# Two bias copies moved up VectorE's order, and two sums of gated tiles moved from GpSimd to VectorE

### Which function is being tuned?

```python
gate_scores = softmax(einsum('btd,ed->bte', x, Wg))
topk_val, topk_idx = top_k(gate_scores, 2)           # E = 8 experts
topk_val = topk_val / (topk_val.sum(-1, keepdims=True) + 1e-9)
comb = (one_hot(topk_idx, E) * topk_val[..., None]).sum(-2)
for e in range(E):
    h = einsum('btd,hd->bth', x, W1[e]) + b1[e]      # 512 columns
    a, b = split(h, 2, axis=-1)
    g = a * sigmoid(b)                               # 256 columns
    out = out + (einsum('bth,dh->btd', g, Wo) + bo) * comb[..., e:e + 1]
return x + gb * out
```

### What does the change do?

VectorE's copy for unit 12 moves from behind gate 9 to behind gate 8, and its copy for unit 15 from behind gate 12 to behind gate 10. GpSimd's chains skip expert 4: VectorE adds the gated tiles of experts 4 and 5 (`pair`, one sum for each token tile, in the place of expert 5's tile), ahead of gates 12 and 13, and GpSimd adds the pair to `acc` in one sum. So GpSimd has ten sums instead of twelve, and VectorE two more 128x256 sums.

```diff
+PAIR = 5
+    SUMMED = tuple(e for e in range(1, E - 1) if e != PAIR - 1)
@@ GpSimd
-            for e in range(1, E - 1):
+            for step, e in enumerate(SUMMED):
                 for t in range(NT):
-                    pool.wait_ge(S["gm_ready"], e * NT + t + 1)
-                    if e > 1:
-                        pool.wait_ge(S["acc_step"], (e - 2) * NT + t + 1)
-                    before = gm[:, 0, t] if e == 1 else acc[:, t]
+                    if e == PAIR:
+                        pool.wait_ge(S["pair_ready"], t + 1)
+                    else:
+                        pool.wait_ge(S["gm_ready"], e * NT + t + 1)
+                    if step > 0:
+                        pool.wait_ge(S["acc_step"], (step - 1) * NT + t + 1)
+                    before = gm[:, 0, t] if step == 0 else acc[:, t]
                     nc.gpsimd.tensor_tensor(acc[:, t], before, gm[:, e, t], ALU.add).then_inc(S["acc_step"], 1)
@@ TensorE
-                pe.wait_ge(S["acc_step"], (E - 3) * NT + t + 1)
+                pe.wait_ge(S["acc_step"], (len(SUMMED) - 1) * NT + t + 1)
@@ VectorE
+            def pair(t):
+
+                dve.wait_ge(S["gm_ready"], PAIR * NT + t + 1)
+                nc.vector.tensor_tensor(gm[:, PAIR, t], gm[:, PAIR - 1, t], gm[:, PAIR, t],
+                                        ALU.add).then_inc(S["pair_ready"], 1)
...
-            for n in range(SLOTS, 2 * SLOTS):
+            for n in range(SLOTS, SLOTS + 3):
                 gate(n)
-                if n == 2 * SLOTS - 3:
-                    dve.wait_ge(S["b1_wide_in"], 16)
-                    dve.wait_ge(S["gm_ready"], SLOTS + 1)
-                    bias_by_dve(2 * SLOTS)
+            dve.wait_ge(S["b1_wide_in"], 16)
+            dve.wait_ge(S["gm_ready"], SLOTS + 1)
+            bias_by_dve(2 * SLOTS)
+            for n in range(SLOTS + 3, SLOTS + 5):
+                gate(n)
+            dve.wait_ge(S["gm_ready"], SLOTS + 4)
+            bias_by_dve(2 * SLOTS + 3)
+            gate(2 * SLOTS - 1)
             after_noted()
             noted(nc.vector.scalar_tensor_tensor(out=two[:], in0=total[:], scalar=TOPK_EPS, in1=kept_sum[:],
                                                  op0=ALU.mult, op1=ALU.add))
+            pair(0)
             gate(2 * SLOTS)
-            dve.wait_ge(S["gm_ready"], 10)
-            bias_by_dve(2 * SLOTS + 3)
             after_noted()
             noted(nc.vector.reciprocal(inv[:], two[:]))
+            pair(1)
             gate(2 * SLOTS + 1)
```

More of the change, by code:

```diff
@@ L175, in adaln_attention_moe @@
             b1_sel_in b1_wide_in bias_by_act bias_by_dve sel_ready b1_rounded b1_ready w1_rounded low_by_pool low_by_dve
-            rows_zeroed hidden_done sig_ready gm_ready acc_step acc_turned acc_t_ready last_turned all_t_ready out_mm
+            rows_zeroed hidden_done sig_ready gm_ready acc_step pair_ready acc_turned acc_t_ready last_turned all_t_ready out_mm
             out_ready""".split()
```

### What did one profiled run look like?

How to read it: one execution, slowest core, us unless ns; L and a number is a source line. 1 busy time by engine, 2 the same in 40 slices (tenths; PEclk the granted TensorE clock), 3 DMA queues, 4 the chain that set the end, 5 groups by cost and what they waited for, 6 DMA issues and landing times.

```text
span 73.7 us, 1428 instructions; the slowest of 8 cores (70.2 to 73.7 us)
## 1 busy us (share of the span) xinstructions
PE 66.3 (90%) x439; PEld 58.3 (79%) x439; DVE 43.1 (58%) x160; ACT 36.1 (49%) x113; POOL 40.1 (54%) x75
## 2 busy tenths in 40 slices
PE   4999918999999999999999999979979999978870
PEld 4986707999999999999999999859848888655450
DVE  2062614045447674762965568891846997699960
ACT  1638400425936638475474835604050789974500
POOL 7333760024382993897499199200398049998300
PEclk9999996599999999999999999999999999999998
DMA  0858989999998999997875100000000000000002
GB/s 2 230 101 176 194 201 261 260 306 372 303 296 266 277 304 349 286 298 255 187 181 153 36 0 0 0 0 9 0 0 4 0 0 0 0 0 0 0 0 71
DMA packets 5737, 9.91 MB, mean 134 GB/s; under 512 B 849, under 2 KB 2257, under 8 KB 5730
## 3 DMA queue, kind: packets, MB, share of 16 engines
q1 hardware_dynamic: 5442, 9.63, 47.0%
q10 hardware_dynamic: 288, 0.20, 0.8%
HBM read 9.69 MB, written 0.13 MB: 133 GB/s over the span
## 4 chain that ended last, share of the span: by engine, by line
PE 64%; DMA 10%; DVE 8%; ACT 7%; SPq 4%; issue 3%; POOL 1%; DVEq 0%
PE bank L333 62%; DMA ident_sb<-consts 10%; ACT bank L672 3%; ACT sig L665 3%; DVE gm L882 2%; DVE bank L888 2%; DVE x_bo L947 1%; POOL rstd L240 1%; PE bank L516 1%; DVE x L845 1%; PE bank L553 1%; SPq L202 1%; SPq L188 1%; SPq L200 1%; SPq L195 1%
## 5 line engine op out<-in xcount | busy, mean ns | idle before, releaser
L727 DVE SCALAR_TENSOR_TENSOR k<-bkv_sb,bank 128x128 f32<-128x128 f32 x12 | 3.5, 289 | 12.9 <-PE bank L333 12.8
L284 POOL TENSOR_SCALAR gq_bias<-one_g,bq_left 128x128 f32<-128x128 f32 x9 | 5.4, 604 | 9.5 <-ACT bq_left_mean L611 9.5
L621 ACT ACTIVATE s<-bank 128x128 f32<-128x128 f32 x12 | 3.3, 278 | 12.4 <-PE bank L333 12.4
L333 PE MATMUL bank<-w_sb,tu 128*128 128x128 f32 x48 | 8.1, 285 | 0.1
L287 POOL TENSOR_SCALAR u_bias<-one_g,beta 128x128 f32<-128x128 f32 x10 | 8.0, 795 | 0.0
L882 DVE SCALAR_TENSOR_TENSOR gm<-bank,kept,sig 128x256 f32<-128x256 f32 x16 | 7.2, 478 | 1.3 <-ACT sig L665 1.1
L603 ACT ACTIVATE w_ahead<-bank 128x256 f32<-128x256 f32 x11 | 4.2, 384 | 6.9 <-PE bank L333 6.9
L333 PEld LDWEIGHTS bank<-w_sb,tu 128*128 128x128 f32 x48 | 7.0, 200 | 0.5 <-DVE tu L716 0.2
L665 ACT ACTIVATE sig<-bank 128x256 f32<-128x256 f32 x16 | 6.0, 382 | 2.7 <-PE bank L333 2.7
L333 PE MATMUL bank<-w_sb 128*128 128x256 f32 x22 | 7.3, 419 | 0.0
L333 PE MATMUL bank<-w_hi,h_hi 128*128 128x512 f32 x16 | 6.6, 414 | 0.8 <-DVE bank L888 0.7
(11 more groups left out here) (162 smaller groups left out, 172.9 us busy)
## 6 DMA issues: line engine op xcount, KB each, us to landing
w_sb<-w_layer SPq DMA_DIRECT2D x11, 320.0 KB, 12.0
w_sb<-w_t SPq DMA_DIRECT2D x8, 256.0 KB, 12.6
w_sb<-b_sel SPq DMA_DIRECT2D x1, 1280.0 KB, 13.2
bkv_sb<-b_kv SPq DMA_DIRECT2D x1, 768.0 KB, 13.0
bkv_sb<-b_kv SPq DMA_DIRECT2D x1, 512.0 KB, 10.2
wmod_sb<-wmod_rest SPq DMA_DIRECT2D x1, 256.0 KB, 13.3
w_sb<-w_layer SPq DMA_DIRECT2D x1, 192.0 KB, 3.9
c_mod_sb<-c_mod ACTq DMA_DIRECT2D x1, 128.5 KB, 3.3
```

Of the source, the lines that this page charges most:

```text
L284: nc.gpsimd.tensor_scalar(gq_bias[:, layer, :], one_g[:], bq_left[:, layer:layer + 1], None, ALU.mult).then_inc(S["gq_bias_ready"], 1)
L333: return nc.tensor.matmul(dst, lhs_t, rhs, start=start, stop=stop, skip_group_check=True)
L621: nc.scalar.activation(s[:], s_bank[:, FIRST], ACT.Copy).then_inc(S["s_ready"], 1)
L727: nc.vector.scalar_tensor_tensor(out=k[:], in0=bkv_sb[:, layer, FIRST], scalar=share, in1=k_bank[:, FIRST], op0=ALU.mult, op1=ALU.add).the ...
```

### How fast was the old version?

| what | before |
|---|---|
| time, median of 3 runs | 75.22 us (74.91 to 75.86) |
| the profiled execution: its time | 75.46 us |
| its span on the slowest core (5), first to last instruction | 73.7 us |
| spans of the other cores | 70.2 to 73.5 us |
| busy in the span: TensorE, VectorE, GpSimd, ScalarE | 90%, 58%, 54%, 49% |
| gated multiply, 128x256, VectorE, 16 times | 478 ns mean |
| sum of gated tiles, 128x256, GpSimd | 739 ns mean |
| VectorE's bias copies, 128x512: start, busy | 64.28, 0.68 us and 66.84, 0.69 us |
| first gate behind each copy: start | 64.87 and 67.50 us |
| TensorE's last expert product: start | 68.15 us |
| TensorE's first turn of an `acc` tile: start | 68.39 us |
| first turn of a tile of expert 7: start | 69.10 us |
| last `out_sb`: start, busy | 71.34, 0.35 us |

### What happened to the run time?

Slower: a run takes 2.7% more time than it did.

The changed kernel took 76.95 us (median of 4 runs, 76.60 to 79.38), the kernel before in the same comparison 75.33 us. The ratio is 1.027 with a 95% interval of 1.018 to 1.036: slower by 1.8% to 3.6%, about 2.0 us. Ratios here leave disturbed executions out and medians do not, so the ratio is the better figure. The profiled execution took 76.66 us, with a span of 74.9 us on its slowest core, now core 1.

A forecast was written before the change was run, and what follows sets the result against it. TensorE was taken to bound the expert stage and VectorE its end, with GpSimd made late by the pairs. Between losses of 1.0 and 0.5 us, 0.7 was taken: 75.22 + 0.7 = 75.9 us, 8 in 10 between 75.1 and 76.7.

The forecast's parts named there:

- the delay in the order of work: End of the expert stage: second `all_t` 1.0 us later, or about 0.5 us if `two` is short; 0.7 us taken.
- The step that failed: Kernel's end, output products included: the 0.7 us taken for the expert stage was simply added to 75.22 us.
- the bias waits: TensorE idle 0.46 and 0.20 us ahead of units 12 and 15; removed, products end 0.9 us sooner, end not gaining.
- Which engine sets the delay: Expert stage: GpSimd, idle until pair 0 near 66.9, ends at 69.95 instead of 68.78; VectorE's gate 15 only 0.3 us later.
- The size of VectorE's part: VectorE up to gate 15: two pairs add some 0.4 us each, waits partly filled, so 69.4, 0.3 us later.
- The tiny operation `two`: VectorE, between gate 11 and pair 0: 0.66 us as in its row; if only some 0.15 us, all comes 0.5 us earlier.
- the middle of the two sums: End of the kernel: 0.7 us, taken between losses of 1.0 us and about 0.5 us, depending on `two`.

### Why was the prediction right or wrong?

The prediction said within 2% and a little slower, 75.9 us, from 75.1 to 76.7. Measured were 76.95 us and a ratio of 1.027 (1.018 to 1.036). The direction was right, and the delay in the order of work was near (0.7 us taken, 0.80 measured); the time was not, since one term was missing.

**The step that failed: the output products and the end behind them were carried over at their old length.** The sum moved the last steps back by 0.5 to 1.0 us and took their durations from before. Count from the start of gate 6, the first gated multiply that stands alone on VectorE, to the end of the last output instruction. On cores at full clock the old lengths were right: 10.99 us instead of 10.19, a delay of 0.80 us. But in the changed kernel's profile the granted clock fell to 0.50 (1.2 GHz) ahead of the output products on three of eight cores, and on four of eight in a second profile. There the eight products took 1.9 to 2.05 us instead of 1.2, and the last output came 11.9 to 12.4 us after gate 6, 0.9 to 1.4 us later than at full clock. Since the time is that of the slowest core, a loss on three cores is a loss of the kernel: in that profile these three spanned 73.7 to 74.9 us and the five at full clock 72.2 to 73.3 us.

The reason for the fall is that TensorE had too little to do at the end. Its last expert product started 1.2 us sooner after gate 6 (the prediction had 0.9), while its turns of `acc`, the tiles that GpSimd sums up, came 0.6 us later, so that 1.63 us of idle time opened ahead of them. With constants multiplied in that gap, and nothing else changed, the clock held on all eight cores and all of them ended at 10.98 to 11.01 us. That kernel's ratio was 1.019 (1.010 to 1.028), with an interval that overlaps the changed kernel's: how much of the 2 us the clock takes in the median is not fixed closer than that. The early finish is not needed for it: with VectorE's two sums and GpSimd's ten, but the copies where they had been, the gap was 0.92 us and the clock fell on four cores.

**That the bias waits go and bring nothing by themselves at the end** was half right. With the copies moved and no pairs, the last output came at 9.81 us, 0.38 us sooner than before, and the ratio was 0.994 (0.989 to 1.000). So this half of the change is a small gain at most, which the pairs more than used up.

**Which engine sets the delay** was half right. The prediction laid 1.0 us on GpSimd, idle until the first pair lands, and only 0.3 us on VectorE. GpSimd does wait (2.16 us), ends 0.87 us later after gate 6 (1.17 was forecast), and the chain that ends last runs through its sums. But VectorE is nearly as late. With the copies early, GpSimd's twelve sums left as they were, and two sums on VectorE that nobody reads, the last gate ended at 8.69 us as in the changed kernel and the last output at 10.80 us. Against 9.81 us without these sums, 0.99 us comes with VectorE's sums alone; GpSimd's wait for the pairs adds only the other 0.19 us to 10.99.

The main cause of the measured outcome is therefore the two sums placed on VectorE when it had hardly any idle time left ahead of its last gate, 0.99 us, and on top of them the clock that falls behind the lengthened end, 0.9 to 1.4 us on the cores where it fell. The pairs alone, without the early copies, gave both, with a ratio of 1.028 (1.022 to 1.034).

**The size of VectorE's part** was 0.3 us and measured 0.61 (the last gate's end, 8.69 against 8.08 after gate 6). The prediction took some 0.4 us for each sum. From the start of gate 11 to the start of gate 15 the kernel with the copies alone takes 65.62 - 62.35 = 3.27 us (core 2), the changed one 69.20 - 64.93 = 4.27 us (core 1), which is 1.00 us for both. By starts, the pairs take 0.34 us, with GpSimd idle, and 0.64 us, beside one of its sums. With the pairs added alone the second, too, met an idle GpSimd and took 0.32 us by starts. So the two sums' own time is about 0.7 us of the 1.00, an estimate from these starts, and the rest is waiting beside GpSimd's sums. The tiny operation `two`, which was 0.66 us before and left the prediction with two sums to choose from (a loss of 1.0 us, or of 0.5 if `two` is short), fell to 0.15 us, but nothing was won by it: the waiting that it had shown turned up at the second pair (0.71 us), at the tiny `share` (0.50 us) and at `x_bo` (1.23 us for two, 0.84 before). So `two` came short and the delay was still 0.80 and not 0.5 us; that the middle of the two sums, 0.7, lies near it is in part luck.

### What carries over to other kernels?

Before work is moved from a saturated engine to one that is busy 58% of the span, count the second engine's idle time in the stage itself, ahead of its last instruction: in the kernel before VectorE's rows showed hardly any behind gate 9, and two sums cost 1.0 us. A row of such an engine can hold waiting for the engine beside it, so that a row that gets shorter need not be a gain. When the order of work lets TensorE finish earlier or waits longer at the end, do not carry the lengths of its last products over; look up the granted clock in the windows of every core, because the slowest one counts. A change of two halves is best timed in halves: the copies alone gave 0.994, the pairs alone 1.028.

### What did the runs show of the hardware?

**Two sources in SBUF, and GpSimd.** VectorE operations that read two tensors from SBUF were long just when GpSimd was at a sum. `two`, of 2 elements, ran from 65.65 to 66.31 before and took 0.15 us after, when GpSimd was idle; the first pair took 0.42 us with GpSimd idle, the second 0.71 us beside a sum that ran from 65.89 to 66.63, and a sum that nobody read 1.03 us. The gates, with one source in PSUM, stayed at 0.45 to 0.49 us throughout, and so did `inv`, of one source, at 0.15 us in the midst of a sum. The Trainium skill, "SBUF — State Buffer", section "SBUF: two separate sides", has a rule for this: GpSimd and a VectorE operation with two SBUF inputs take a shared pair of ports, the first for its whole instruction, and the other is blocked. The traces here agree, in that such an operation ends a short time behind the end of GpSimd's sum, by 0.27 us for the second pair (66.90 against 66.63). The same operations with and without a sum of GpSimd beside them bear it out. The second pair took 0.40 us where the pairs were added alone, because GpSimd was idle there, and 0.71 us in the changed kernel. `two` took 0.15 us in both of these kernels, with GpSimd idle, and 0.49 us with the copies alone, where GpSimd was at a sum. That it is the ports by which the one waits for the other is the page's account; no run here could tell it from another cause of the same wait.

**The clock.** TensorE's idle time ahead of the turns and the cores, of eight, whose clock fell ahead of or within the output products: none and none (before), 0.40 us and none (copies alone), 0.60 us and none (pairs made earlier), 0.92 us and four (pairs alone), 1.34 to 1.42 us and four (copies early, sums that nobody reads), 1.63 us and three, in a second profile four (changed), and, with that gap filled by products of constants, none. Cores of one execution with the same order of work, equal to 0.02 us up to the turns, differ in whether it falls and where: the output products took 1.13 us on some and 2.05 us on others. What decides it core by core stayed open. So did the early fall, which in the profiles stood on two cores before and on one core or none in the other kernels.
